# Attention scores: k's lo products in 64-row tiles, paired behind both hi products

## The chip, the cores and the metric

The kernel runs on one core of one Trainium2 chip. The metric is the device time of one launch in microseconds, as the median of several runs. The program is one launch that computes a two-layer model: a recurrent layer with its feed-forward part, then a cross-attention layer with a mixture of experts.

## The reference, cut to what matters

The change lies in the cross-attention of the second layer. There are 8 batches of 512 tokens, 16 heads of 64, and the whole is computed in float32:

```python
qp = jnp.einsum('btm,em->bte', q, Wq)
kvp = jnp.einsum('btm,em->bte', kv, Wkv)
kvp = kvp.reshape(b, tk, DIM_HEAD, 2, HEADS)
kvp = jnp.transpose(kvp, (3, 0, 4, 1, 2))
k, v = (kvp[0], kvp[1])
qh = jnp.transpose(qp.reshape(b, tq, DIM_HEAD, HEADS), (0, 3, 1, 2))
scores = jnp.einsum('bhid,bhjd->bhij', qh, k) * SCALE
attn = jax.nn.softmax(scores, axis=-1)
out = jnp.einsum('bhij,bhjd->bhid', attn, v)
out = jnp.transpose(out, (0, 2, 1, 3)).reshape(b, tq, HEADS * DIM_HEAD)
return jnp.einsum('bte,de->btd', out, W0)
```

## The kernel before, in words

The program is written engine by engine. Each phase holds one stream of instructions for each engine, in the order of the source, and semaphores tie the streams together. Nothing reorders them.

The attention phase walks over 8 batches and, in each, over 8 pairs of heads: 64 steps. A step works on four tiles of 128 query rows (m = 0 to 3) and two heads (hd = 0, 1). For each tile and head TensorE makes a block of 128 x 512 scores in a bank of PSUM, `sA` for head 0 and `sB` for head 1, two banks each, used in turn by m. VectorE takes the negative row maximum (line 1744), ScalarE the exponential with its row sum (line 1669), VectorE the inverse of the sum (line 1738), GpSimd multiplies by it (line 1871), and TensorE turns the result in 128 x 128 pieces (line 1522), which ScalarE and VectorE copy out of PSUM (lines 1677 and 1751). The probabilities of a whole step then meet the values in `weigh_v` (line 1535), whose outputs are 64 columns wide and so use the left and right half of the array in turn, and `output` (line 1545) multiplies by the output weights.

q and k are split in a hi part, rounded to the type float32r, and a lo part, the rest. `qs[:, u, hd, :]`, named `at_q_stack`, holds a head's 64 rows of hi and 64 rows of lo, stacked over the 128 partitions. For head 0 the hi rows are partitions 0 to 63, for head 1 partitions 64 to 127; the lo rows are in the other half. `kh` (`at_k_hi_twice`) and `kl` (`at_k_lo_twice`) hold the hi or the lo part of k for each head twice, in both halves. So one product over 128 rows of `qs` with `kh` makes (q hi + q lo) times k hi, and one with `kl` makes (q hi + q lo) times k lo. The function `scores` issues both for head 1 and then both for head 0 (lines 1513 and 1514), and the second of each signals `scored`. Before the first product of a head it waits on `exped`, until the exponential that last read this bank is done.

The order on TensorE in a step is: scores of tile 0, projection of the next step's q (`project_q`, line 1499), turn and output of the step before, scores of tile 1, turn, scores of tile 2, turn, values of the step before, scores of tile 3, turn, router pieces in some steps, output. On the other engines it is the order of their `body` functions: VectorE, for instance, takes the maxima of tile 0, then inverses and a copy, and later those of tiles 1 and 2 in a row.

The recurrent phase of the first layer is not touched, but the prediction reads rows of it: its products of 64 rows (lines 389 and 422) use partitions 0 to 63 and 64 to 127 in turn, between products of 128 rows (lines 430, 409 and 399). A float32 product stands in the trace as two records, a float32r product and a transpose as one.

Of the kernel before, what the change touches and what calls it, by code (L numbers as in the profile page):

```python
# [1378 lines left out]
def attention_phase(nc, k, d, rt):  # L1379
# [6 lines left out]
    HALVES = (slice(0, HD), slice(HD, P))  # L1386
    with ctx:
# [9 lines left out]
        qs = sb("q_stack", [P, 2, 2, S], F32R)  # L1397
        kr = sb("k_raw", [P, 2, 2, S])
        kh = sb("k_hi_twice", [P, 2, 2, S], F32R)
        kl = sb("k_lo_twice", [P, 2, 2, S], F32R)  # L1400
# [8 lines left out]
        sA = [ps(f"scores_a{i}", [P, S]) for i in range(2)]  # L1409
        sB = [ps(f"scores_b{i}", [P, S]) for i in range(2)]  # L1410
# [9 lines left out]
        scored, maxed, exped, inverted = sem("scored"), sem("maxed"), sem("exped"), sem("inverted")  # L1420
# [13 lines left out]
        with nc.Block() as block:  # L1434
# [53 lines left out]
            def _(pe):  # L1488
# [14 lines left out]
                def scores(s, p, m):  # L1503
                    u, n = p % 2, NT * s + m
                    if m == 0:
                        pe.wait_ge(q_lo, s + 1)
                        pe.wait_ge(k_lo, s + 1)
                    q = slice(m * P, (m + 1) * P)
                    for i, hd in enumerate((1, 0)):
                        if not (isinstance(n, int) and n < 2):  # L1510
                            pe.wait_ge(exped, 2 * n - 3 + i)
                        bank = (sA, sB)[hd][m % 2]
                        pe.matmul(bank[:], qs[:, u, hd, q], kh[:, u, hd, :], start=True, stop=False)  # L1513
                        pe.matmul(bank[:], qs[:, u, hd, q], kl[:, u, hd, :], start=False, stop=True).then_inc(scored, 1)  # L1514

                def turn(n, m):
                    for i, hd in enumerate((1, 0)):
# [62 lines left out]
                def body(b, w):  # L1580
                    first, last, r1, r2 = flags(b)
                    for p in range(PAIRS):
# [5 lines left out]
                        p2, w2 = ((p + 1), w) if p + 1 < PAIRS else (0, 1 - w)  # L1588

                        scores(s, p, 0)  # L1590
                        if new:
                            pe.wait_ge(q_lo, s + 1)
# [12 lines left out]
                        if older:  # L1605
                            output((p - 2) % PAIRS, s - 2, 1)

                        scores(s, p, 1)
                        if old:
                            turn(n - 1, 3)  # L1610

                        scores(s, p, 2)
                        turn(n, 0)
                        if old:
# [1030 lines left out]
```

## Time and profile before

| what | value |
|---|---|
| median of 3 runs | 1889.21 us (1888.82 to 1890.94) |
| profiled execution, its own time | 1891.61 us |
| its span in the profile | 1889.8 us |
| TensorE busy in the span | 1638.9 us (87%) |
| VectorE busy | 1266.3 us (67%) |
| ScalarE busy | 948.3 us (50%) |
| GpSimd busy | 912.7 us (48%) |
| attention stage in the trace | 550.6 us (first score product) to about 1504 us |

The span runs from the first to the last instruction of the profiled execution. Busy time counts the records of an engine, overlapping ones once. A record of a matmul is longer than the step from one matmul to the next, because matmuls run into each other; what one costs in a row of them is the distance of their starts. PEld is TensorE's weight load, which can run beside a matmul. Idle time is put down to what the trace takes to have ended it.

### The profile page before, as it was taken

Reading aid. Unit: us, or ns where it says so; the run is one execution under the profiler, and the core shown is the slowest. Engines: PE = TensorE matmul, PEld = TensorE weight load, DVE = VectorE, ACT = ScalarE, POOL = GpSimd, SP = SyncE. Lnnn points to the kernel's source line nnn. Section 1 sums busy time; section 2 is a strip of 40 time slices with the busy share of each in tenths; the row PEclk is TensorE's granted clock in tenths of the full one; section 3 lists DMA queues with packets and bytes.
Section 4 is the critical chain, followed back from the end, with each engine's and each line's share of the span. In section 5 each row is a group of like instructions: output and inputs, shape, how many; then the busy total and the mean of one; then the engine's idle time right before and its main releaser. Section 6 shows DMA issues by size and latency. Waiting matters only on the chain. (4 is left out here: it accounts for less than half of the span.)

```text
span 1889.8 us, 33553 instructions
## 1 busy us (share of the span) xinstructions
PE 1638.9 (87%) x10250; PEld 1297.0 (69%) x10251; DVE 1266.3 (67%) x2844; ACT 948.3 (50%) x2068; POOL 912.7 (48%) x1048
## 2 busy tenths in 40 slices
PE   5476739999969999999999999999999928999990
PEld 3376627777757777777777777777777716888870
DVE  5546846766658787787878878788787753434335
ACT  2244336666646666666666666666666622222210
POOL 2023344444336565676675766766667531222220
PEclk9687759999989999999999999999999968999995
DMA  6265124444352222222222222312222042222218
GB/s 234 85 135 107 51 92 154 167 149 159 142 171 75 73 85 73 84 82 82 93 87 55 95 82 89 102 57 96 85 79 76 20 153 65 69 70 69 69 59 269
DMA packets 115904, 190.83 MB, mean 101 GB/s; under 512 B 13312, under 2 KB 57472, under 8 KB 113472
## 3 DMA queue, kind: packets, MB, share of 16 engines
q1 hardware_dynamic: 104496, 167.29, 28.8%
q0 software_dynamic: 6480, 17.74, 2.5%
q10 hardware_dynamic: 4800, 4.20, 0.7%
q8 instruction: 68, 1.11, 0.3%
q14 instruction: 60, 0.49, 0.1%
HBM read 130.22 MB, written 58.89 MB: 100 GB/s over the span
## 5 line engine op out<-in xcount | busy, mean ns | idle before, releaser
L1871 POOL TENSOR_SCALAR xnT<-xnT,at_inverse_sums 128x512 f32<-128x512 f32 x512 | 349.0, 695 | 303.3 <-DVE at_inverse_sums L1738 299.6
L1522 PE MATMUL at_turned<-ident,xnT 128*128 128x128 f32 x2048 | 270.1, 273 | 1.0 <-POOL xnT L1871 0.6
L1669 ACT ACTIVATE xnT<-at_scores_b,at_neg_max 128x512 f32<-128x512 f32 x256 | 176.7, 690 | 185.2 <-DVE at_neg_max L1744 183.6
L1522 PEld LDWEIGHTS at_turned<-ident,xnT 128*128 128x128 f32 x2048 | 237.2, 140 | 43.9 <-POOL xnT L1871 11.9
L1744 DVE TENSOR_REDUCE at_neg_max<-at_scores_b 128x1 f32<-128x512 f32 x256 | 174.8, 683 | 21.4 <-PE at_scores_b L1514 19.8
L1669 ACT ACTIVATE xnT<-at_scores_a,at_neg_max 128x512 f32<-128x512 f32 x256 | 175.4, 685 | 0.1
L1744 DVE TENSOR_REDUCE at_neg_max<-at_scores_a 128x1 f32<-128x512 f32 x256 | 174.0, 680 | 0.2 <-PE at_scores_a L1514 0.2
L2381 POOL DMA_INDIRECT expert_result<-ex_y,ex_result_numbers x71 | 68.0, 958 | 214.3 <-DVE ex_result_numbers L2487 161.5
L1885 POOL TENSOR_TENSOR at_k_lo_twice<-at_k_raw,at_k_hi_twice 128x512 fp32r<-128x512 f32 x128 | 161.5, 1285 | 3.0 <-POOL rt_rows L2112 2.3
L2462 ACT ACTIVATE ex_hidden<-ex_h_psum 128x512 f32<-128x512 f32 x71 | 42.4, 597 | 205.9 <-PE ex_h_psum L2412 205.9
L1513 PE MATMUL at_scores_b<-at_k_hi_twice,at_q_stack 128*128 128x512 f32 x256 | 137.0, 535 | 2.7 <-DVE at_q_stack L1731 2.7
L1751 DVE COPY xnT<-at_turned 128x512 f32<-128x512 f32 x128 | 86.9, 679 | 75.9 <-PE at_turned L1522 75.9
L2428 PE MATMUL ex_y_psum<-route_w,ex_hidden_T 128*128 x568 | 134.5, 380 | 0.9 <-DVE ex_hidden_T L2477 0.9
L1545 PE MATMUL at_out<-at_w,at_o_T 128*128 128x256 f32 x512 | 133.0, 382 | 1.5 <-DVE x_res L1759 0.8
L1751 DVE COPY at_probs_T<-at_turned 128x512 f32<-128x512 f32 x128 | 86.8, 678 | 49.6 <-PE at_turned L1522 49.5
L1535 PE MATMUL at_out<-at_probs_T,at_v 128*64 128x256 f32 x1024 | 117.6, 382 | 1.7 <-DVE x_res L1759 1.7
L1535 PE MATMUL at_out<-xnT,at_v 128*64 128x256 f32 x1024 | 117.6, 382 | 0.0
L1677 ACT ACTIVATE xnT<-at_turned 128x512 f32<-128x512 f32 x128 | 76.4, 597 | 72.6 <-PE at_turned L1522 72.5
L2428 PEld LDWEIGHTS ex_y_psum<-route_w,ex_hidden_T 128*128 128x128 f32 x568 | 102.4, 190 | 12.2 <-issue 1.1
L1759 DVE SCALAR_TENSOR_TENSOR x_res<-at_out,tanh_gates,x_res 128x512 f32<-128x512 f32 x128 | 95.3, 744 | 15.9 <-PE at_out L1545 14.2
L2472 DVE TENSOR_TENSOR ex_rows_T_lo<-ex_rows_turned,ex_rows_T_hi 128x256 fp32r<-128x256 f32 x71 | 30.1, 424 | 112.7 <-ACT ex_rows_T_hi L2455 112.7
L1677 ACT ACTIVATE at_probs_T<-at_turned 128x512 f32<-128x512 f32 x128 | 76.4, 597 | 53.4 <-PE at_turned L1522 53.4
(304 smaller groups left out, 3798.4 us busy)
## 6 DMA issues: line engine op xcount, KB each, us to landing
at_k_raw<-k_rows SPq DMA_DIRECT2D x256, 128.0 KB, 2.7
v_rows<-bn_v_out SPq DMA_DIRECT2D x32, 512.0 KB, 2.8
k_rows<-bn_k_out SPq DMA_DIRECT2D x32, 512.0 KB, 2.9
at_w_q<-wq_halves SPq DMA_DIRECT2D x64, 256.0 KB, 3.0
at_v<-v_rows SPq DMA_DIRECT2D x16, 1024.0 KB, 5.1
ex_rows<-expert_in SPq DMA_DIRECT2D x72, 128.5 KB, 2.0
gate_raw_weights<-M_rows SPq DMA_DIRECT2D x16, 512.0 KB, 6.5
x_res<-in_x SPq DMA_DIRECT2D x8, 512.0 KB, 5.4
```

Source lines behind the costliest of these rows:

```text
L1513: pe.matmul(bank[:], qs[:, u, hd, q], kh[:, u, hd, :], start=True, stop=False)
L1522: last = pe.transpose(tp[hd][:, j, :], pr[:, m, hd, j * P:(j + 1) * P], k.ident[:])
L1535: last = pe.matmul(op[HALVES[hd], g * 2 * P:(g + 1) * 2 * P], v[:, p // GP_, j, at:at + HD], pT[p % 2][:, g, hd, j, :], start=(j == 0), st ...
L1545: last = pe.matmul(op[:, t * D:(t + 1) * D], oT[:, (2 * g + t) * P:(2 * g + t + 1) * P], w0[:, p, :], start=True, stop=True)
L1669: act.activation(pr[:, m, hd, :], bank[:], ACT.Exp, bias=nmax[:, m, hd:hd + 1], accum_out=sums[:, m, hd:hd + 1]).then_inc(exped, 1)
L1677: act.activation(pT[u][:, m // 2, 0, :, at], tp[0][:], ACT.Copy).then_inc(a_copied, 1)
L1744: dve.tensor_reduce(nmax[:, m, hd:hd + 1], bank[:], AX.X, ALU.max, negate=True).then_inc(maxed, 1)
L1751: dve.tensor_copy(pT[u][:, m // 2, 1, :, at], tp[1][:]).then_inc(b_copied, 1)
L1759: dve.scalar_tensor_tensor(out=xs, in0=op[:].rearrange("p (t e) -> p t e", t=2), scalar=k.tg[:, 2:3], in1=xs, op0=ALU.mult, op1=ALU.add).t ...
L1871: pool.tensor_scalar(pr[:, m, hd, :], pr[:, m, hd, :], rinv[:, m, hd:hd + 1], 1.0, ALU.mult, ALU.mult).then_inc(normed, 1)
L1885: last = pool.tensor_tensor(kl[:, u, hd, :], kr[:, u, hd, :], kh[:, u, hd, :].bitcast(F32), ALU.subtract)
L2428: last = pe.matmul(yp[u][:], hT[:, u, f, :], ro.w2[:, bass.ds(e, 1), f, :], start=(f == 0), stop=(f == FC - 1))
```

## The change

`scores` issues the hi products of both heads first, head 1 and then head 0, each with its wait on `exped`. The lo products of both heads follow. They no longer take all 128 rows: `HALVES[hd]` picks partitions 0 to 63 for head 0 and 64 to 127 for head 1, which is the half of `qs` that holds q's hi part. The tile of the array is then 64 rows by 128 columns, at row 64 for head 1 and at row 0 for head 0. What is computed loses the product of q's lo with k's lo. The other engines' instructions, and what they wait for, are the same.

```diff
                             pe.wait_ge(exped, 2 * n - 3 + i)
                         bank = (sA, sB)[hd][m % 2]
                         pe.matmul(bank[:], qs[:, u, hd, q], kh[:, u, hd, :], start=True, stop=False)
-                        pe.matmul(bank[:], qs[:, u, hd, q], kl[:, u, hd, :], start=False, stop=True).then_inc(scored, 1)
+                    for hd in (1, 0):
+                        bank, rows = (sA, sB)[hd][m % 2], HALVES[hd]
+                        pe.matmul(bank[:], qs[rows, u, hd, q], kl[rows, u, hd, :], start=False, stop=True).then_inc(scored, 1)
```

On TensorE, a call of `scores` behind the value product stood like this before (`at_scores_b` is the bank of head 1, `at_scores_a` that of head 0, and the last row is the turn of the step's tile 1):

```order
L1513 MATMUL at_scores_b<-at_k_hi_twice,at_q_stack 128x512
L1514 MATMUL at_scores_b<-at_k_lo_twice,at_q_stack 128x512
L1513 MATMUL at_scores_a<-at_k_hi_twice,at_q_stack 128x512
L1514 MATMUL at_scores_a<-at_k_lo_twice,at_q_stack 128x512
L1522 MATMUL at_turned<-ident,xnT 128x128 x8
```

The same place on TensorE after the change, where line 1516 is the new lo product and the turn has moved to line 1524:

```order
L1513 MATMUL at_scores_b<-at_k_hi_twice,at_q_stack 128x512
L1513 MATMUL at_scores_a<-at_k_hi_twice,at_q_stack 128x512
L1516 MATMUL at_scores_b<-at_k_lo_twice,at_q_stack 128x512
L1516 MATMUL at_scores_a<-at_k_lo_twice,at_q_stack 128x512
L1524 MATMUL at_turned<-ident,xnT 128x128 x8
```

Head 1's lo product has moved behind head 0's hi product. The 128x512 is the shape of the output, which is unchanged; the rows of the contraction, 64 in place of 128 for the lo products, do not stand in it.

## Rows read from the trace of the kernel before

**Rows 1.** Page, part 2: granted TensorE clock in 40 slices, tenths.
```profile
PEclk9687759999989999999999999999999968999995
```

**Rows 2.** Windows view, attention stage: busy time of each engine, clock, DMA.
```profile
550.00:1504.00 954.00, 934.22 (x6173) 731.05 (x6174) 761.58 (x1648) 615.87 (x1491) 637.67 (x780) 1.00 0.26 80
```

**Rows 3.** Groups of TensorE, attention stage: busy us, mean ns | idle before.
```profile
L1514 PE MATMUL at_scores_b<-at_k_lo_twice,at_q_stack 128*128 128x512 f32 x256 | 101.5, 397 | 0.0
...
L1514 PE MATMUL at_scores_a<-at_k_lo_twice,at_q_stack 128*128 128x512 f32 x255 | 100.4, 394 | 0.0
```

**Rows 4.** Waits of TensorE and PEld, attention: total us, times, longest.
```profile
PE at_proj L1499 <- issue: 18.2, 27, 1.1
...
PE at_turned L1522 <- POOL xnT L1871: 0.6, 2, 0.4
...
PEld at_scores_b L1513 <- ACT xnT L1669: 23.8, 62, 0.4
...
PEld at_out L1535 <- issue: 10.6, 63, 0.2
```

**Rows 5.** Timeline of TensorE, one call of scores: start us, us, instruction.
```profile
910.36 0.48 PE L1513 MATMUL at_scores_b<-at_k_hi_twice,at_q_stack 128*128 128x512 f32 x1
910.67 0.40 PE L1514 MATMUL at_scores_b<-at_k_lo_twice,at_q_stack 128*128 128x512 f32 x1
910.90 0.39 PE L1513 MATMUL at_scores_a<-at_k_hi_twice,at_q_stack 128*128 128x512 f32 x1
911.13 0.39 PE L1514 MATMUL at_scores_a<-at_k_lo_twice,at_q_stack 128*128 128x512 f32 x1
911.36 0.38 PE L1522 MATMUL at_turned<-ident,xnT 128*128 128x128 f32 x2
```

**Rows 6.** Timeline of TensorE, narrow windows: values, then scores.
```profile
912.60 0.39 PE L1535 MATMUL at_out<-at_probs_T,at_v 128*64 128x256 f32 x2
...
915.62 0.39 PE L1535 MATMUL at_out<-at_probs_T,at_v 128*64 128x256 f32 x2
915.93 0.50 PE L1513 MATMUL at_scores_b<-at_k_hi_twice,at_q_stack 128*128 128x512 f32 x1
...
916.27 0.40 PE L1514 MATMUL at_scores_b<-at_k_lo_twice,at_q_stack 128*128 128x512 f32 x1
```

**Rows 7.** Timeline of TensorE, recurrent stage, narrow windows at the tile changes.
```profile
200.17 0.28 PE L430 MATMUL ml_o_psum<-ml_v_centred_and_ones,gate_raw_weights 128*128 128x65 f32 x1
...
200.37 1.16 PE L389 MATMUL ml_qk<-xnT,ctxT 64*128 64x128 f32 x16
...
200.58 0.39 PE L389 MATMUL ml_qk<-xnT,ctxT 64*128 64x128 f32 x4
...
201.37 0.79 PE L422 MATMUL ml_o_psum<-ml_state,ml_q_decayed 64*128 64x65 f32 x12
...
201.87 0.28 PE L422 MATMUL ml_o_psum<-ml_state,ml_q_decayed 64*128 64x65 f32 x2
202.08 0.38 PE L409 MATMUL ml_state_psum<-ml_v_centred_and_ones,ml_k_weighted 128*128 128x130 f32 x1
...
202.29 0.39 PE L409 MATMUL ml_state_psum<-ml_v_centred_and_ones,ml_k_weighted 128*128 128x130 f32 x2
...
202.85 1.05 PE L399 MATMUL gate_psum<-ml_centre,ctxT 128*128 128x128 f32 x8
```

**Rows 8.** Timeline of TensorE, VectorE and GpSimd in the next step.
```profile
924.49 0.48 PE L1513 MATMUL at_scores_b<-at_k_hi_twice,at_q_stack 128*128 128x512 f32 x1
...
930.08 0.50 PE L1513 MATMUL at_scores_b<-at_k_hi_twice,at_q_stack 128*128 128x512 f32 x1
...
931.11 1.03 PE L1522 MATMUL at_turned<-ident,xnT 128*128 128x128 f32 x8
...
926.79 0.68 DVE L1744 TENSOR_REDUCE at_neg_max<-at_scores_b 128x1 f32<-128x512 f32 x1
...
929.66 1.37 POOL L1871 TENSOR_SCALAR xnT<-xnT,at_inverse_sums 128x512 f32<-128x512 f32 x2 [1.88 <-DVE at_inverse_sums L1738]
```

## The prediction

> **What bounds the kernel now.** I first looked for the engine that sets the pace of the attention stage, because the change touches nothing else. On the page TensorE's granted clock, low in places at the start and near the end, stands at 9 tenths in every slice from the thirteenth to the thirty-second, all but the first 17 us of this stage [rows 1]. Over the stage alone, 550 to 1504 us, TensorE is busy 934.2 of 954 us at a granted clock of 1.00, that is 2.4 GHz, while VectorE is busy 761.6, GpSimd 637.7 and ScalarE 615.9 us [rows 2]. A busy share could still hide waits, so I read the waits of TensorE in the same stretch: 18.2 us in 27 pieces ahead of the projection (line 1499), and 0.6 us ahead of the transposes that wait for the softmax [rows 4]. So TensorE's own instruction stream is the critical path. What is added to it lengthens the stage; only the 27 idle pieces can swallow some of it, at most once each.
>
> How much a product costs in that stream is read from the starts, not from the durations, since matmuls overlap: the records of the lo products last 394 to 397 ns [rows 3], but in rows 5 the four products of a call start at 910.36, 910.67, 910.90 and 911.13 and the transposes follow at 911.36. So one 512-column product costs 0.23 us of the stream (0.69 over three). The 0.31 behind the first is there already, with nothing for this change in it.
>
> **The change part by part.** It removes no instruction: 256 calls (8 batches x 8 pairs x 4 tiles, the count of rows 3) issue four products each, before and after. Three things alter.
>
> First, the two lo products use 64 of 128 rows, one the lower and one the upper half. If they run together they cost one slot. The recurrent stage has that form: line 389 issues products of 64 rows alternately to both halves. Its records from 200.58 on cost (201.37 - 200.58)/14 = 0.056 us each, where those with all 128 rows cost (202.85 - 202.29)/5 = 0.112 us [rows 7]. Two tiles therefore do overlap, almost by a factor of two. Saving per call: 0.23 less about 0.01 for the second start = 0.22 us.
>
> Second, each call now changes from 128-row to 64-row tiles and back. The trace has both directions, and each is paid twice over: the last product must get through before the new weights are loaded, and these weights are not loaded behind a running product. In: the last 128-row record starts at 200.17, the first 64-row pair at 200.37, the next pair at 200.58, with 0.112 as the normal step: 0.20 + 0.21 - 2 x 0.112 = 0.19 us. Out: 201.87, 202.08, 202.29: 0.21 + 0.21 - 2 x 0.112 = 0.20 us [rows 7]. The attention stage has another change of tiles, from the 64-column tiles of the value product to the scores: pairs there step by (915.62 - 912.60)/14 = 0.216, then come 0.31 and 0.34, and the latter would be 0.235: 0.31 + 0.34 - 0.216 - 0.235 = 0.20 us [rows 6]. The waits call the same gap a wait for the exponential: the weight load of line 1513 idles 23.8 us in 62 pieces, 0.38 each, once a step and always behind the value product; that into the value product is 10.6/63 = 0.17 [rows 4]. I take 0.19 for each of two changes: 0.38 us a call.
> The rows show a wait at each change of tile shape, 0.19 to 0.20 us; that is what the Trainium skill states (TensorEngine Tiling (Array Packing), Key Properties: changing the mode, not the tile, drains the engine), without a price. Another page has figures: TensorE: Matmul & The Clock Gate gives a lone matmul (398 + N)/2.4 ns, 166 ns over its streaming (Single matmul latency), and a 128-column weight load 107 ns (LDWEIGHTS). As an estimate by them a change costs 0.27 us, and the sum would be 256 x (0.54 - 0.22) = +82 us, some 1970 us; the rows that show such a change say less.
>
> Third, the results come in another order. Head 1's lo product started 0.31 us into the call [rows 5]; now it starts at 0.31 + 0.23 + 0.09 for the emptying, and 0.10 of weight load follow: 0.73, so VectorE's first maximum can start 0.42 us later. Head 0's lo product started at 0.77 and now works from 0.74 on, no change. ScalarE's exponential and GpSimd's division follow from the maxima. Cover: in the step shown VectorE starts the maxima of the call that began at 924.49 only at 926.79, 2.3 us later, as other work held it; GpSimd divides from 929.66 for 1.37 us, to 931.03, and the transposes that need it start at 931.11, the tightest place [rows 8]. From the start of a call to the transposes of its results three calls pass, and these grow by 0.16 each, 0.48 in all, so the chain gains more time than the 0.42 it needs. I cost it at nothing; without that cover it would be at most 0.4 us in each of 64 steps, 27 us. The wait for head 0's old exponential now holds back head 1's lo product too; that bank was read a call or more earlier, so nothing.
>
> Sum: 256 x (0.38 - 0.22) = 256 x 0.16 = +41 us. Of the 27 idle pieces ahead of the projection (18.2/27 = 0.67 us on average [rows 4]) each can hide up to 0.16 us, together 4.3; the copy it waits for moves with part of it, so I take 3.5. Net +37.5 us. The profiled execution took 1891.61 us (span 1889.8); it becomes 1929.1. It lies 2.4 us above the median of the three runs, 1889.21, so the forecast is 1927 us.
>
> Bounds: with 0.17 a change (the smaller idle of rows 4) the sum is 256 x 0.12 - 4.3 = +26, 1915 us. Upwards: if the new weights waited until the record of a 512-column product ends, 0.395 us behind its start in place of 0.23 [rows 3, 5], a change would cost 0.165 + 0.10 = 0.265 and the sum 256 x (0.53 - 0.22) - 4 = +75, 1965 us. The 256-column record of rows 6 lasts 0.39 and its successor starts 0.31 behind it, so the end of the record is not what is waited for; I stay near 0.19.
>
> **Rivals.**
> A. No wait at the change, on the faster side: the fp32r products of one call keep the array full, since the weights of the lower half load while the upper half still works and the lo pair slips behind the hi product. Place: between the hi product of head 0 and the lo pair, 256 times; price 0; it decides the sign as soon as a change costs under 0.11 us. Then 256 x 0.22 = -56 us: 1833 us. For it: the overlap of line 389. Against: three changes of rows 6 and 7, each near 0.2, one of them into this very fp32r product.
> The Trainium skill states such a rule (TensorE: Matmul & The Clock Gate, Packing small matmuls: two row tiles take one matmul plus about 4 ns, and weight loads run ahead when the row group differs); by it the lo pair is free of a wait. In this trace it holds inside a run of 64-row tiles and fails at its edges.
> B. The tiles don't overlap: 512 columns of fp32r in both halves take turns. Then the saving of 0.22 is gone: 256 x 0.38 - 4 = +93, 1982 us. For it: the trace has no 64-row product of this type. Against: both tile shapes it has (lines 389 and 1535) overlap.
> C. The long change, 1965 us, worked out above.
> D. The later maxima reach the path at 931: up to 27 us more, 1954 us. For it: the thin margin of rows 8. Against: the extra time that three calls give.
>
> **How the numbers follow.** My forecast with its own range of 1912 to 1940: 0.75. A 0.09, a cheap change that just balances the saving 0.02, B 0.05, C 0.06, D 0.03. The range of 8 in 10 runs from 1905 to 1955; it takes the forecast's cases, D, and somewhat dearer or cheaper changes. Faster by over 0.2% (A and half the balance) 0.10; within 0.2%, about 4 us, which is what a measurement can tell, 0.01; slower 0.89.
>
> **What would show it.** In the timeline of a call after: hi, hi at 0.23 to 0.31, then the lo pair some 0.31 behind the hi of head 0, both lo records within 0.01 us of each other, and the transposes some 0.42 behind them. The step that took 14.15 us (915.93 in rows 6 to 930.08 in rows 8) should take 14.8. The weight loads of the lo product of head 1 should show idle time before them, 256 pieces; those of the transposes as well. The clock should stay at 1.00. Idle time of TensorE at line 1499 should shrink by 3 to 4 us. The forecast is wrong if the lo pair starts 0.23 behind (A), if its two records start 0.23 apart (B), or if idle time for the division appears at the transposes (D).

## The result, and the profile after

The changed kernel takes 1913.91 us as the median of 4 runs (1912.34 to 1918.61), where the kernel before, run beside it, took 1890.08 us (4 runs). The ratio is 1.0129, with a 95% interval of 1.0114 to 1.0144: 1.3% slower, or 24 us. The profiled execution took 1914.10 us with a span of 1912.3 us, 22.5 us more than that of before.

On the page of the changed kernel the first two parts and the groups that matter read so (groups: busy us, mean ns of one | idle before, what ended it):

```profile
PE 1676.5 (88%) x10250; PEld 1244.3 (65%) x10251; DVE 1263.9 (66%) x2844; ACT 947.6 (50%) x2068; POOL 909.4 (48%) x1048
...
PEclk9687669999989999999999999999999967999995
...
L1524 PE MATMUL at_turned<-ident,xnT 128*128 128x128 f32 x2048 | 278.2, 278 | 1.5 <-POOL xnT L1873 1.4
...
L1516 PE MATMUL at_scores_b<-at_k_lo_twice,at_q_stack 64*128 64x512 f32 x256 | 127.3, 497 | 0.0
L1516 PE MATMUL at_scores_a<-at_k_lo_twice,at_q_stack 64*128 64x512 f32 x256 | 126.9, 496 | 0.0
...
L1516 PEld LDWEIGHTS at_scores_b<-at_k_lo_twice,at_q_stack 64*128 64x128 f32 x256 | 46.9, 183 | 93.8 <-issue 93.8
```

TensorE is busier by 38 us of records, though it now multiplies less; the clock row has its nines where [rows 1] had them. The lo products use 64 rows, and their records have grown from 394 to 397 ns [rows 3] to 496 to 497. The last row is new: the weight load of head 1's lo product stands idle before it in all 256 calls.

The windows view over the attention stage (length, then busy time of TensorE, its weight load, VectorE, ScalarE, GpSimd, then clock and DMA), to be held against [rows 2]:

```profile
549.50:1525.50 976.00, 957.54 (x6174) 665.89 (x6174) 758.97 (x1647) 614.43 (x1490) 635.10 (x780) 1.00 0.25 78
```

The stage is 22 us longer, at the same clock and with the same work on the other engines, so the whole loss lies here. Its waits (us in all, times, longest), which answer to [rows 4]:

```profile
PEld at_scores_b L1516 <- issue: 93.8, 256, 0.7
...
PEld at_turned L1524 <- issue: 36.2, 149, 0.2
...
PEld at_proj L1499 <- issue: 34.1, 63, 1.2
...
DVE at_neg_max L1746 <- PE at_scores_b L1516: 34.6, 34, 2.9
...
PE at_proj L1499 <- issue: 17.3, 27, 0.9
```

The weight load waits going in (first row, 0.37 us each) and coming out, ahead of the turn (0.24) and of the projection. VectorE waits longer for head 1's scores, 34.6 us in 34 pieces, where it was 19.8 in 24 before. Ahead of the transposes TensorE still waits for the division only 1.4 us in all. The timeline of TensorE shows a call behind the value product and the next one ahead of the projection; the row at 924.27 comes from a narrow window and is the second piece of the turn:

```profile
923.01 0.50 PE L1513 MATMUL at_scores_b<-at_k_hi_twice,at_q_stack 128*128 128x512 f32 x1
923.35 0.40 PE L1513 MATMUL at_scores_a<-at_k_hi_twice,at_q_stack 128*128 128x512 f32 x1
923.68 0.50 PE L1516 MATMUL at_scores_b<-at_k_lo_twice,at_q_stack 64*128 64x512 f32 x1
923.68 0.49 PE L1516 MATMUL at_scores_a<-at_k_lo_twice,at_q_stack 64*128 64x512 f32 x1
924.11 1.09 PE L1524 MATMUL at_turned<-ident,xnT 128*128 128x128 f32 x8
...
924.27 0.38 PE L1524 MATMUL at_turned<-ident,xnT 128*128 128x128 f32 x2
...
926.13 0.40 PE L1513 MATMUL at_scores_a<-at_k_hi_twice,at_q_stack 128*128 128x512 f32 x1
926.46 0.50 PE L1516 MATMUL at_scores_b<-at_k_lo_twice,at_q_stack 64*128 64x512 f32 x1
926.46 0.50 PE L1516 MATMUL at_scores_a<-at_k_lo_twice,at_q_stack 64*128 64x512 f32 x1
926.89 0.96 PE L1499 MATMUL at_proj<-at_xn_hi,at_w_q 128*128 128x512 f32 x3
```

Both lo products start together, 0.33 us behind head 0's hi product, and the next work starts 0.43 behind them. Before, three slots of 0.23 stood there [rows 5]. So a call ahead of a turn pays 0.33 + 0.43 + 0.06 (the turn's first piece takes 0.16 where the others take 0.11) - 0.69 = 0.13 us more, as far as two digits tell. Medians over all calls, from the starts in the trace in nanoseconds, are 0.327, 0.003 and 0.426, with 0.057 for the turn's first piece and 0.232 for a slot, and give 0.117; ahead of the projection, whose first product takes 0.34 in place of 0.235, they give 0.165.

The step lengths show where this arrives. They are the distances between the first score products of tile 0 in the trace, averaged over the third to the seventh batch, one column for each head pair of a batch (us). "Stage" runs from the first to the last product of head 1. The other rows belong to the experiments below.

| kernel | pair 0 | 1 | 2 | 3 | 4 | 5 | 6 | 7 | stage |
|---|---|---|---|---|---|---|---|---|---|
| before | 14.15 | 14.12 | 15.30 | 15.53 | 16.53 | 14.57 | 15.89 | 15.01 | 953.0 |
| after | 14.66 | 14.67 | 15.31 | 15.85 | 16.65 | 15.11 | 16.01 | 15.62 | 975.9 |
| order only | 14.15 | 14.12 | 15.28 | 15.53 | 16.53 | 14.57 | 15.89 | 15.19 | 954.1 |
| same half | 15.58 | 15.57 | 16.03 | 16.02 | 17.52 | 16.18 | 16.39 | 16.09 | 1027.1 |
| slot left out | 13.21 | 13.28 | 15.70 | 14.91 | 16.26 | 13.70 | 15.72 | 14.69 | 922.9 |
| lo first, tile 3 | 14.09 | 14.11 | 15.32 | 15.48 | 16.52 | 14.54 | 15.89 | 15.15 | 953.3 |
| pairs 2, 4, 6 | 14.14 | 14.13 | 15.50 | 15.52 | 16.88 | 14.58 | 16.23 | 15.27 | 962.0 |
| pairs 0, 1, 5 | 14.66 | 14.67 | 15.10 | 15.52 | 16.52 | 15.09 | 15.66 | 15.00 | 961.6 |
| ahead of waits | 14.14 | 14.13 | 15.29 | 15.76 | 16.30 | 14.80 | 15.89 | 15.26 | 957.6 |
| elsewhere | 14.43 | 14.41 | 15.50 | 15.65 | 16.66 | 14.87 | 16.01 | 15.13 | 964.4 |

In pairs 0, 1 and 5 the step grew by 0.51 to 0.55, as 3 x 0.117 + 0.165 = 0.52 says. Pairs 2, 4 and 6 grew by 0.01 to 0.12, pair 3 by 0.32, pair 7 by 0.61.

### The profile page after: what moved, and what is told of

The parts are those of the page before. It is cut to its first block and busy times, and to the rows that moved or that the text cites. A ratio compares the mean times of both kernels' runs of the same rounds, so it can differ in the third digit from the quotient of the medians.

```text
span 1912.3 us, 33553 instructions
## 1 busy us (share of the span) xinstructions
PE 1676.5 (88%) x10250; PEld 1244.3 (65%) x10251; DVE 1263.9 (66%) x2844; ACT 947.6 (50%) x2068; POOL 909.4 (48%) x1048
## 5 line engine op out<-in xcount | busy, mean ns | idle before, releaser
L1524 PE MATMUL at_turned<-ident,xnT 128*128 128x128 f32 x2048 | 278.2, 278 | 1.5 <-POOL xnT L1873 1.4
L1524 PEld LDWEIGHTS at_turned<-ident,xnT 128*128 128x128 f32 x2048 | 223.9, 140 | 59.7 <-issue 36.2
L1746 DVE TENSOR_REDUCE at_neg_max<-at_scores_b 128x1 f32<-128x512 f32 x256 | 175.4, 685 | 42.4 <-PE at_scores_b L1516 34.6
L1516 PE MATMUL at_scores_b<-at_k_lo_twice,at_q_stack 64*128 64x512 f32 x256 | 127.3, 497 | 0.0
L1516 PE MATMUL at_scores_a<-at_k_lo_twice,at_q_stack 64*128 64x512 f32 x256 | 126.9, 496 | 0.0
L1516 PEld LDWEIGHTS at_scores_b<-at_k_lo_twice,at_q_stack 64*128 64x128 f32 x256 | 46.9, 183 | 93.8 <-issue 93.8
```

Source lines behind the costliest of these rows:

```text
L1516: pe.matmul(bank[:], qs[rows, u, hd, q], kl[rows, u, hd, :], start=False, stop=True).then_inc(scored, 1)
L1524: last = pe.transpose(tp[hd][:, j, :], pr[:, m, hd, j * P:(j + 1) * P], k.ident[:])
L1746: dve.tensor_reduce(nmax[:, m, hd:hd + 1], bank[:], AX.X, ALU.max, negate=True).then_inc(maxed, 1)
```

## Experiments

### Is it the change of tiles, and is the saving real

My theory T: two changes of tile shape a call against one slot saved. The first rival puts the loss on head 1's later scores. The first run takes the new order alone, all over 128 rows:

```diff
-                        bank, rows = (sA, sB)[hd][m % 2], HALVES[hd]
-                        pe.matmul(bank[:], qs[rows, u, hd, q], kl[rows, u, hd, :], start=False, stop=True).then_inc(scored, 1)
+                        bank = (sA, sB)[hd][m % 2]
+                        pe.matmul(bank[:], qs[:, u, hd, q], kl[:, u, hd, :], start=False, stop=True).then_inc(scored, 1)
```

> Only the order is changed: both hi products, then both lo products, all over 128 rows, as in the kernel before. No change of tiles and nothing saved. Theory T (the time of the changed kernel is two changes of tile shape a call against one product slot saved): the stream of TensorE is as before, head 1's scores come about 0.23 us later, and the total is within 4 us of before, 1886 to 1894 us. Rival R (a good part of the 24 us comes from the later maxima of head 1, which delay exponentials, divisions and transposes): 5 to 15 us slower than before, 1895 to 1905 us, with gaps ahead of transposes growing by as much.

Measured: 1891.71 us against 1889.62, ratio 1.0010 (1.0001 to 1.0019), 2 us. T stands and R falls; the order by itself costs no more than this. The table places what there is: pair 7, +0.18 us, and no other step.

The second run keeps the order of before and takes only the 64-row tiles, none beside another:

```diff
-                        pe.matmul(bank[:], qs[:, u, hd, q], kl[:, u, hd, :], start=False, stop=True).then_inc(scored, 1)
+                        rows = HALVES[hd]
+                        pe.matmul(bank[:], qs[rows, u, hd, q], kl[rows, u, hd, :], start=False, stop=True).then_inc(scored, 1)
```

> The order of before (hi, lo, hi, lo), with each lo product in its 64-row tile over q's hi part. Four changes of tile shape a call, no two tiles side by side. The trace of the changed kernel has 0.327 us from hi to lo and 0.425 from lo to the next with about 0.06 to 0.11 more behind it, against 0.232 a slot. Theory T: a pair of changes costs 0.35 us whatever stands around it, so a call costs 0.70 more than before, 256 x 0.70 = 179 us, less 12 to 20 taken up by idle places: about 2050 us (2035 to 2065). Rival S (the emptying is tied to the two weight loads for tiles side by side, not to the change itself): no slower than the changed kernel, 1890 to 1914 us.

Measured: 2056.72 us, ratio 1.0874 (1.0853 to 1.0896), 167 us slower. The timeline of TensorE in one call, and the windows view at the start of the stage:

```profile
1003.83 0.51 PE L1513 MATMUL at_scores_b<-at_k_hi_twice,at_q_stack 128*128 128x512 f32 x1
1004.27 0.49 PE L1515 MATMUL at_scores_b<-at_k_lo_twice,at_q_stack 64*128 64x512 f32 x1
1004.69 0.50 PE L1513 MATMUL at_scores_a<-at_k_hi_twice,at_q_stack 128*128 128x512 f32 x1
1005.11 0.50 PE L1515 MATMUL at_scores_a<-at_k_lo_twice,at_q_stack 64*128 64x512 f32 x1
1005.54 1.09 PE L1523 MATMUL at_turned<-ident,xnT 128*128 128x128 f32 x8
```

```profile
552.00:576.00 24.00, 24.00 (x57) 14.11 (x56) 10.92 (x20) 10.30 (x25) 10.19 (x13) 0.51 0.37 118
576.00:1688.00 1112.00, 1107.59 (x6192) 719.79 (x6191) 752.12 (x1643) 620.68 (x1474) 634.17 (x779) 1.00 0.22 67
```

Every product now lies 0.42 us ahead of the next, where 0.23 was: each change adds about 0.19 us, with no pair of tiles about. Rival S falls. Of the 167 us about 10, an estimate, are due to something else: the profiled execution stayed at 1.2 GHz (0.51 of full speed) from 552 to 576 us, where the kernel before had a granted clock of 0.92 from 552 to 575 and the changed one 0.97 (half of 24 us, less some 2 us that the kernel before lost there).

The third run puts both lo products on one half, so that they cannot overlap. Head 1's then takes q's lo part in place of its hi part:

```diff
-                        bank, rows = (sA, sB)[hd][m % 2], HALVES[hd]
+                        bank, rows = (sA, sB)[hd][m % 2], HALVES[0]
```

> As the changed kernel, but both lo products use partitions 0 to 63, one tile, so they cannot run together; head 1's lo product then takes q's lo part in place of its hi part. Changes of tile shape as in the changed kernel. Theory T: the second lo product costs its slot of 0.22 us again, 256 x 0.22 = 56 us more than the changed kernel, less a few us taken up at idle places: 1960 to 1970 us, and the two lo records start 0.22 to 0.23 us apart in place of 0.003. Rival U (the side by side start in the trace is only a record, and the two tiles take turns on the array already): the same as the changed kernel, 1910 to 1918 us.

Measured: 1961.29 us, ratio 1.0370 (1.0346 to 1.0395), 47 us above the changed kernel. Its timeline in one call, and the windows view of its first 21 us:

```profile
1001.08 0.40 PE L1513 MATMUL at_scores_a<-at_k_hi_twice,at_q_stack 128*128 128x512 f32 x1
1001.40 0.50 PE L1516 MATMUL at_scores_b<-at_k_lo_twice,at_q_stack 64*128 64x512 f32 x1
1001.75 0.39 PE L1516 MATMUL at_scores_a<-at_k_lo_twice,at_q_stack 64*128 64x512 f32 x1
1002.06 1.20 PE L1499 MATMUL at_proj<-at_xn_hi,at_w_q 128*128 128x512 f32 x4
```

```profile
552.00:573.00 21.00, 21.00 (x54) 13.23 (x55) 9.69 (x19) 9.51 (x24) 9.96 (x12) 0.50 0.38 129
```

Rival U falls: side by side saves a slot. In pairs 0 and 1 the step is 0.90 to 0.92 us longer than in the changed kernel, 0.23 for each of four calls. The hi to lo distance is 0.32 and lo to the next 0.31; between the two lo products it is 0.35, which holds the 0.10 of a first weight load. So a change reads as two parts: 0.09 us more from the last product of one shape to the first of the other, and 0.10 behind that first one, where the next weights are loaded with nothing to cover it. Only their sum is tested, by the run with four changes. This run, too, started at 1.2 GHz, until 573 us, though it has no more changes of tiles than the changed kernel; of the 51 us that its stage is longer this made some 7, an estimate, as the table's steps account for 8 x 5.5 = 44.

### What is a shorter stream worth

> The kernel before without head 0's lo product: three products a call, all over 128 rows, no change of tiles. Its scores for head 0 lack k's lo part. It is what the pair would cost if the changes of tile shape were free, and shows what a shorter stream is worth. Theory T (a slot of 0.232 us, worth its full length where TensorE sets the pace and nothing where VectorE's chain does, as in the steps with router work): 256 x 0.232 = 59 us less the part in the steps that already wait, 0.1 to 0.25 of them: 45 to 53 us faster, 1837 to 1845 us. Rival V (other engines are close behind everywhere): under 30 us faster, over 1860 us.

The edit is in the kernel before:

```diff
-                        pe.matmul(bank[:], qs[:, u, hd, q], kh[:, u, hd, :], start=True, stop=False)
-                        pe.matmul(bank[:], qs[:, u, hd, q], kl[:, u, hd, :], start=False, stop=True).then_inc(scored, 1)
+                        last = pe.matmul(bank[:], qs[:, u, hd, q], kh[:, u, hd, :], start=True, stop=(hd == 0))
+                        if hd == 1:
+                            last = pe.matmul(bank[:], qs[:, u, hd, q], kl[:, u, hd, :], start=False, stop=True)
+                        last.then_inc(scored, 1)
```

Measured: 1861.60 us against 1891.99, ratio 0.9840 (0.9827 to 0.9854), 30 us faster. I had expected 45 to 53, and here theory T missed; rival V asked for under 30, over 1860 us, and is nearly right. TensorE gained 0.94 us a step in pair 0, which is the full 4 x 0.232, but pair 2 became longer, 15.30 to 15.70, and pairs 4, 6 and 7 gained 0.17 to 0.32. The waits of TensorE in the whole program show where it went, against 18.2 and 0.6 in [rows 4]:

```profile
PE at_proj L1499 <- issue: 32.4, 28, 1.7
...
PE at_turned L1524 <- POOL xnT L1873: 10.6, 18, 1.7
```

So had the changes of tile shape been free, the pair would have brought about 30 us, not the 56 of my rival A. Pair 2 grew by 0.4 because the second wait stands there: two turns in it wait for GpSimd's division, which follows VectorE's work, and they give back half of what pair 1 had saved (pairs 1 and 2 together gained 0.45).

### Can a change of tiles that is there anyway be used

The value product already works in another tile shape. In this run tile 3's call, which follows it, takes the lo pair first, so that it adds one change and not two:

```diff
+                    if m == 3:
+                        for i, hd in enumerate((1, 0)):
+                            if not (isinstance(n, int) and n < 2):
+                                pe.wait_ge(exped, 2 * n - 3 + i)
+                            bank, rows = (sA, sB)[hd][m % 2], HALVES[hd]
+                            pe.matmul(bank[:], qs[rows, u, hd, q], kl[rows, u, hd, :], start=True, stop=False)
+                        for hd in (1, 0):
+                            bank = (sA, sB)[hd][m % 2]
+                            pe.matmul(bank[:], qs[:, u, hd, q], kh[:, u, hd, :], start=False, stop=True).then_inc(scored, 1)
+                        return
```

> Only tile 3's call is changed, the one behind the value product: the pair of lo products in 64-row tiles first, then both hi products. The change of tile shape behind the value product is there anyway, so one change is added and one slot saved. Theory T: 0.31 to the pair, 0.42 to the hi products, 0.34 and 0.23 behind: 1.30 us in place of 0.31 + 0.34 + 3 x 0.235 = 1.36 us, 64 x 0.056 = 3.6 us faster, 1885 to 1888 us. Rival W (a change between two tiled shapes costs more than one to the full array, or the maxima that come later cost as much): the same as before or slower, 1889 to 1895 us.

Measured: 1892.06 us against 1891.99, ratio 1.0003 (0.9993 to 1.0012). TensorE's timeline has the distances that were expected:

```profile
902.82 0.50 PE L1514 MATMUL at_scores_b<-at_k_lo_twice,at_q_stack 64*128 64x512 f32 x1
902.82 0.50 PE L1514 MATMUL at_scores_a<-at_k_lo_twice,at_q_stack 64*128 64x512 f32 x1
903.25 0.50 PE L1517 MATMUL at_scores_b<-at_k_hi_twice,at_q_stack 128*128 128x512 f32 x1
903.59 0.40 PE L1517 MATMUL at_scores_a<-at_k_hi_twice,at_q_stack 128*128 128x512 f32 x1
903.82 1.04 PE L1532 MATMUL at_turned<-ident,xnT 128*128 128x128 f32 x8
```

0.43, 0.34 and 0.23, 1.00 us from the pair to the turn, where the call took 1.03 to 1.05 before [rows 8: 930.08 to 931.11]. Pair 0's step is 0.06 shorter, just as worked out, pair 1's only 0.01. But pair 7's is 0.14 longer, and the sum is nothing: the price of a change is right, and so is the half of rival W that speaks of later maxima.

Then also tile 2's lo pair was moved, behind the turn and ahead of the value product:

```diff
+                    if m == 2:
+                        (both hi products only, head 1 then head 0)
...
                         turn(n, 0)
+                        low_pair(s, p, 2)
                         if old:
                             weigh_v(b1, p1, s - 1)
```

> As the run with tile 3's lo products first, and tile 2's pair of lo products is moved behind the turn, right ahead of the value product; that adds one change and saves one slot again. Theory T: another 64 x 0.06 = 4 us, if the later scores of tile 2 do not reach the path, together 7 us faster, 1881 to 1885 us. Rival X (tile 2's scores are over 1 us later, VectorE's maxima of tiles 1 and 2 stand in a row, and the inverse of tile 1's sums stands behind them, so the transposes behind the value stage wait): slower than before, 1892 to 1930 us, with idle time of GpSimd or TensorE ahead of the turn of tile 1.

Measured: 1896.10 us, ratio 1.0027 (1.0018 to 1.0036), 4 to 5 us slower, at the low end of rival X. But what X named as the cause does not stand in the trace, apart from pair 7's later maxima, as in the run before. The turn of tile 0 has only two products before it now, and it waits for its bank: it starts 0.36 us behind the second hi product, where a slot takes 0.23. Its input was there, as GpSimd had divided by 912.40. VectorE was still copying the turn of the step before out of the same bank, until 913.42 (second row below, VectorE).

```profile
912.88 0.48 PE L1524 MATMUL at_scores_b<-at_k_hi_twice,at_q_stack 128*128 128x512 f32 x1
...
912.73 0.69 DVE L1775 COPY at_probs_T<-at_turned 128x512 f32<-128x512 f32 x1 [1.89 <-PE at_turned L1545]
...
913.20 0.40 PE L1524 MATMUL at_scores_a<-at_k_hi_twice,at_q_stack 128*128 128x512 f32 x1
913.56 0.63 PE L1545 MATMUL at_turned<-ident,xnT 128*128 128x128 f32 x4
```

### Where 10 us of the cost vanished

256 calls at the measured prices (192 at 0.117, 64 at 0.165) make 33.0 us, the stage grew by 22.9. Theory T2 said that this vanished in the steps that wait, pairs 2, 4 and 6. Two runs have the change in 96 calls each, by `if p in (2, 4, 6):` and by `if p in (0, 1, 5):` around the new form, the old form else.

> The change only in the steps of head pairs 2, 4 and 6 of each batch, 24 of 64 steps, 96 of 256 calls; the other calls are as before. In the traces these steps grew from 15.30, 16.53 and 15.89 us to 15.31, 16.65 and 16.01 us, where a step without router work grew by 0.51 to 0.55. Theory T2 (10 us of the cost vanish in places where TensorE already waited for a chain through VectorE, and these lie in these steps): 8 x 0.25 = 2 us slower than before, at most 5 with the first batch and the neighbours. Rival Y (the cost is spread evenly over the stage): 3/8 of 24 = 9 us slower.

Measured: 1900.53 us against 1892.09, ratio 1.0040 (1.0027 to 1.0053), 8 us.

> The change only in the steps of head pairs 0, 1 and 5, again 96 of 256 calls. Theory T2: these steps pay all of it, 24 x 0.53 = 12.7 us slower than before, less up to 1 in the short first step: 11 to 13 us, and in every call the hi to lo distance is 0.33 and lo to the next 0.42. Rival Y (spread evenly): 9 us slower.

Measured: 1899.13 us, ratio 1.0037 (1.0025 to 1.0049), 7 us. Both come out as rival Y had it, and T2 falls. The table tells why it fell. With the change in pair 5 alone of its neighbours, step 5 grows by 0.52 and step 6, which is untouched, shrinks by 0.23; in the same way pair 2 shrinks by 0.20 behind pair 1. With the change in pair 6, the untouched step 7 grows by 0.26. What is hidden crosses the border of a step.

The timeline of the kernel before shows what carries it, from pair 5 into the projection of pair 6 (TensorE, VectorE, ScalarE in turn):

```profile
985.24 1.03 PE L1522 MATMUL at_turned<-ident,xnT 128*128 128x128 f32 x8
...
985.88 0.69 DVE L1751 COPY xnT<-at_turned 128x512 f32<-128x512 f32 x1 [1.89 <-PE at_turned L1522]
986.49 0.74 DVE L1759 SCALAR_TENSOR_TENSOR x_res<-at_out,tanh_gates,x_res 128x512 f32<-128x512 f32 x1
...
993.63 0.68 DVE L1744 TENSOR_REDUCE at_neg_max<-at_scores_a 128x1 f32<-128x512 f32 x1
...
993.75 0.69 ACT L1669 ACTIVATE xnT<-at_scores_b,at_neg_max 128x512 f32<-128x512 f32 x1 [1.41 <-DVE at_neg_max L1744]
...
995.57 0.60 ACT L1649 ACTIVATE at_xn_hi<-at_proj 128x512 fp32r<-128x512 f32 x1
...
996.20 0.69 DVE L1726 TENSOR_TENSOR at_xn_lo<-at_proj,at_xn_hi 128x512 fp32r<-128x512 f32 x1 [1.11 <-ACT at_xn_hi L1649]
...
997.00 1.17 PE L1499 MATMUL at_proj<-at_xn_hi,at_w_q 128*128 128x512 f32 x4 [1.09 <-issue]
```

Tile 3's turn at 985.24 releases VectorE, which then works without a pause until 994.3. ScalarE waits for its maxima, then copies the hi half of the projection's input, VectorE makes the lo half from it, and the projection waits for that, 11.8 us behind the turn. Between the two TensorE has three calls, tiles 2 and 3 of pair 5 and tile 0 of pair 6, and whatever these cost is hidden. The same holds from pair 3 to 4, and inside pair 2 from the turn of tile 3 to that of tile 1. The waits of pair 2 do not stand among those of TensorE, whose records overlap (0.6 us in [rows 4]), but among those of its weight load, with 27 of the 37 pieces in pair 2:

```profile
PEld at_turned L1522 <- POOL xnT L1871: 11.3, 37, 0.8
```

That is theory T3, and two more runs with 96 calls each test it, by where the calls stand and not by which step they belong to:

```diff
+                    if (m in (2, 3) and p in (2, 3, 5, 6)) or (m == 0 and p in (3, 4, 6, 7)):
```

> The change in 12 of the 32 calls of a batch, 96 of 256: tiles 2 and 3 of the steps of head pairs 2, 3, 5 and 6, and tile 0 of pairs 3, 4, 6 and 7. These are the calls that stand on TensorE between the turn of tile 3 and a place where TensorE waits (the projection of pairs 3, 4, 6, 7, the turn of tile 1 in pair 2). Theory T3: VectorE runs without a pause from its copy of that turn to the wait, so TensorE's extra time in between is hidden. The cost is 1 to 4 us, from the first and last batch, which lack some of these waits, and from the later maxima ahead of pair 7. Rival Y (the loss spreads evenly over the calls, as the two runs with 96 calls each seemed to show): 8 to 9 us slower.

```diff
+                    if m == 1 or (m == 0 and p in (0, 1, 2, 5)):
```

> The change in 12 other calls of a batch, again 96: tile 1 of every step, and tile 0 of pairs 0, 1, 2 and 5. None of them stands ahead of such a wait. Theory T3: the full price of the stream, 64 calls ahead of a turn at 0.117 us and 32 ahead of the projection at 0.165 us, 12.8 us slower, 11 to 13. Rival Y: 8 to 9 us slower.

Measured: 1899.24 us against 1894.21 for the first, ratio 1.0028 (1.0018 to 1.0038), 5 us; 1906.37 us for the second, ratio 1.0064 (1.0051 to 1.0078), 12 us. The second is what T3 says, and not what Y says. The first is just above T3's 1 to 4 us and clearly below Y's 8 to 9. At full price 96 calls of either set would cost 12.8 us. The two stages grew by 4.6 and 11.4, so 8.2 and 1.4 us were hidden, 9.6 of the 10 (tile 1 of pair 2 does stand ahead of a wait: step 2 of the second run grew by 0.20 where its calls cost 0.28). In the table the steps 3 and 4 of the first run add up to no change (+0.23 and -0.23), step 2 as well; steps 5 and 6 keep 0.23, which pays for tiles 2 and 3 of pair 6, and step 7 keeps another 0.25. So the wait of pair 7 is of another kind: it does not hide tiles 2 and 3 of pair 6 and suffers from later maxima, as the run with the order alone showed (+0.18). The timeline at the maxima of tile 3 of pair 6 shows why: three rows of the kernel before, then one of the run with the order alone and one of the changed kernel.

```profile
1006.90 1.39 DVE L1731 SCALAR_TENSOR_TENSOR at_q_stack<-at_proj,at_q_stack 64x512 fp32r<-64x512 f32 x2
...
1007.84 0.40 PE L1514 MATMUL at_scores_b<-at_k_lo_twice,at_q_stack 128*128 128x512 f32 x1
...
1008.33 0.69 DVE L1744 TENSOR_REDUCE at_neg_max<-at_scores_b 128x1 f32<-128x512 f32 x1
...
1008.13 0.69 DVE L1746 TENSOR_REDUCE at_neg_max<-at_scores_b 128x1 f32<-128x512 f32 x1 [0.21 <-PE at_scores_b L1516]
...
1017.47 0.69 DVE L1746 TENSOR_REDUCE at_neg_max<-at_scores_b 128x1 f32<-128x512 f32 x1 [0.52 <-PE at_scores_b L1516]
```

Before, VectorE comes from its work on q at 1008.29 and starts at 1008.33 without idling, but the product that it needs had begun only at 1007.84, and its record lasts until 1008.24. There is hardly any room, so it waits 0.21 us with the order alone and 0.52 in the changed kernel.

Last, tile 3's lo pair first, but not in pairs 2 and 7, where it had lost: `if m == 3 and p not in (2, 7):` in the run above.

> The lo pair first behind the value product, as in the run with tile 3 alone, but not in the steps of head pairs 2 and 7, where that run lost 0.02 and 0.14 us a step. Theory T2: 48 steps times 0.06 us less what steps 4 and 6 hide, 1.5 to 3 us faster than before: a ratio of 0.9985 to 0.999, at the edge of what can be measured. Rival W (the later maxima eat it in other steps as well): no change, ratio 1.000.

Measured: 1892.02 us against 1892.09, ratio 0.9998 (0.9989 to 1.0007). Pair 7 still took 15.19, as it hangs on tile 3 of pair 6, which had the new form: VectorE waits 0.18 us for its scores. No version here that keeps all products beats the kernel before. All score products in 64-row tiles, which would spare changes within a call, was not tried.

## Why the prediction was right and where it missed

The direction, the range and the main mechanism (two changes of tile shape against one slot) held: 1913.91 us lies in 1905 to 1955. It lies just inside the forecast's own range of 1912 to 1940, and 13 us under the 1927 given. The working forecast +37.5 us; 24 were measured. Two terms missed, both to the same side: the price of a change, 8 us too dear, and what is hidden, 7 us too small.

**Who bounds.** That TensorE's stream sets the pace held in the steps of pairs 0, 1 and 5, to within 0.03 us of 0.52. It held less as a rule for the stage: the idle view showed 18.2 us of waits, and the run with a slot left out showed that of 59 us saved only 30 arrive.

**The saving.** 0.22 us a call for two tiles side by side was right; the run on one half gave 0.23.

**The changes of tile.** This step was a little too dear. I took 0.19 us each from [rows 6 and 7], that is 0.38 a call, for a net of 0.16. Measured are 0.34 a call ahead of a turn and 0.39 ahead of the projection, net 0.117 and 0.165. Going in cost 0.095 + 0.10 as forecast. Coming out ahead of a turn, the second part cost 0.06 in place of 0.10: the turn's first piece took 0.166 us and the others 0.109. No run shows why it is less. The sum was 41 us where 33 came.
The estimate by the figures of the Trainium skill (TensorE: Matmul & The Clock Gate, Single matmul latency and LDWEIGHTS), 0.27 us a change, is not borne out here; 0.17 to 0.19 was measured. The statement of the Trainium skill that changing the tiling mode drains the engine (TensorEngine Tiling (Array Packing), Key Properties) agrees with the 0.095 us beyond a slot from hi to lo.

**What is hidden.** This step failed more. I let each of 27 idle pieces hide one call's 0.16 and took 3.5 us. Hidden were 33.0 - 22.9 = 10 us: a wait swallows every call since the turn from which VectorE has been busy, three calls and not one, and in pair 2 the turns of tiles 3 and 1 wait as well. Those the prediction did not see, as it read the transposes' waits from TensorE (0.6 us) and not from its weight load (11.3 us). The idle time at the projection fell from 18.2 to 17.3 us only, because it moved both ways: by the pieces in the trace it fell by 1.5 us ahead of pair 6, 1.2 ahead of pair 4 and 0.3 ahead of pair 3, and rose by 2.1 ahead of pair 7.

**The later maxima.** Costed at nothing, with rival D at up to 27 us. The run of the order alone gave 2 us, all in pair 7, a place that I had not looked at, and the 2.1 us ahead of pair 7 in the changed kernel are of that kind; the thin margin of [rows 8] held.

**The rivals.** A (no wait at the change) and B (no overlap) fell on the runs with no pairs and with the same half. Even had A been right about the changes, its 56 us would have been about 30. C, the long change, fell: 0.327 us from hi to lo, not 0.395.

**The signs named.** The pair started 0.33 behind (0.31 named), its halves together, the next work 0.43 behind (0.42 named), the step took 14.66 (14.8 named), and the clock stayed at 1.00. Idle time at line 1499 was to shrink by 3 to 4 us; it shrank by 0.9. Idle time of TensorE for the division, the sign of rival D, was 1.4 us against 0.6.

## What to carry to other kernels

Two 64-row products side by side save one slot, but a stay in that tile shape costs two changes, 0.12 to 0.17 us more than the one slot of 512 columns it saves; by these figures it pays with two or more slots saved in a stay, an estimate that no run here tested. Where a neighbour already forced one of the changes the stream gained 0.06 us a stay at best, and the whole kernel nothing. What a change of instructions costs can be read beforehand from a place in the same trace that has it already, start to start.
How much of it will be hidden can't be read from idle time alone: look at the weight load's waits beside TensorE's, follow each wait back to the instruction from which the waited chain runs by itself, and count everything that the engine does in between.

## What the runs showed of the hardware

- Two products of 64 rows by 512 columns in fp32r start 3 ns apart; put on one half they start 0.35 us apart, and the call takes 0.23 us more.
- A change from 128-row to 64-row tiles or back costs 0.095 us to the first product and 0.10 us behind it, 0.06 ahead of transposes. With four changes a call each costs 0.19 us.
- In the profiled executions of two runs (four changes a call; both lo products on one half) the clock granted at the start of the stage stayed at 1.2 GHz for 24 and 21 us, while TensorE's records cover that time fully (24.00 of 24.00, 21.00 of 21.00). In the changed kernel, with as many changes of tiles as the second, the granted clock there was 0.97. The cause stays open.
